# Two chunks per PSUM bank, a reordered front, and a shorter token stage in a graph-and-attention kernel

## The chip, the cores and the metric

The kernel runs on one NeuronCore of a Trainium2 chip. The metric is the device time of one execution in microseconds (us). All arithmetic is float32.

## The reference

The input is a matrix `x` of 12,500 rows and 256 columns, and a list of 212,500 edges sorted by destination, each with a source row, a destination row and one of 8 types. Two layers are added to `x`:

- A relational graph layer. With `h = layernorm(x)`, every edge sends `h[src] @ weight[type]` to its destination. The sum over a node's edges, divided by their number, and `h @ sl_w.T + sl_b` are added to `x`.
- A slice attention. With `y = layernorm(x)`, each of 8 heads forms 64 softmax weights per row from `y`, sums the rows into 64 tokens by these weights, lets the tokens attend to each other, and gives each row its weighted mixture of the results through `W_out`.

## The kernel before

The rows are padded to 98 tiles of 128. The edges are padded to 98 x 17 chunks of 128, so 17 chunks belong to each tile's share of the edge list. Seven tiles make a turn, and there are 14 turns. The program has four blocks one behind the other, with a barrier of all engines between them.

**The front** (`prepare`). SP issues every load and store in the order written. Per turn `i`, VectorE takes the statistics of seven tiles (`bn_stats`, `bn_aggr`, L398 to L405), ScalarE the square root (L457), VectorE the reciprocal and shift, ScalarE writes the normalised rows `hn` (L467), and SP stores them to `table` in DRAM. `x_t` holds three turns of `x`. In the first seven turns (`EDGE_TURNS`) SP also loads integer lists of the edges (`raw`: destination, type, source, and the destinations shifted by one, from which the order is checked), ScalarE converts them (L445), VectorE computes keys (L343 to L351), TensorE transposes them, ScalarE copies them out (`srcs`, `keys`). `raw` is a single buffer: SP issues the next turn's lists when this turn's have been converted. At turn 7 VectorE judges the lists (`judge`), and the start offsets go through DRAM (`starts`, `start_row`). The last row of each relation weight is subtracted from the others: `w_last` holds that row broadcast to 128 partitions by a DMA, and VectorE subtracts at turns 8 and 9 (L416). Five small products fold the slice weights into `wxs` and `bfull` (`fold(0)` to `fold(4)`) at turns 8 to 12; TensorE's part of the last is L526 and L527, 32 products. ScalarE clears the accumulator `acc` plane by plane behind each turn (L474).

**The main pass** (`main_pass`). GpSimd gathers each chunk's 128 source rows from `table` with one indirect DMA (L1113), into one of 17 buffers; a buffer may be refilled when the chunk that used it one tile ago has been multiplied (semaphore `summed`). TensorE multiplies the rows with a one-hot matrix `spot` over type and place (L1286: per chunk two products of 96 columns, each in two passes), into one of `BANKS` = 3 PSUM banks. VectorE adds the result to `acc` at the chunk's offset (L1209, semaphore `added`) and builds `spot` for the next tile in four batches (L1189). Between the chunks of one tile, TensorE, VectorE and ScalarE do the steps of three earlier tiles at fixed places `S_...` of a 51-step schedule: the product of `acc` with the relation weights (L1301), layernorm, logits, softmax (L735 to L754), the running sums (L759) and the token products (L848). Each engine first loads a flag and branches to this path, or to a general one that is not taken here. The slices and the new `x` go to `mid` in DRAM.

**The token stage** (`token_stage`) is a chain of small products and VectorE steps. SP meanwhile issues 9 weight loads and `KEPT` = 42 loads of tiles of `mid` into `sl` (L1397). TensorE has filler products (`keep`, L1448) between the steps.

**The output pass** (`output_pass`) has per tile eight product passes on TensorE (L1533), a bias addition on GpSimd (L1522) and an addition on VectorE (L1551); SP loads the remaining tiles of `mid` into freed buffers, ScalarE's queue stores the result.

## Time and profile before

| | us |
|---|---|
| median of 3 runs | 2523.21 |
| range of the runs | 2520.03 to 2523.46 |
| the profiled execution's own time | 2520.91 |
| its span in the trace | 2519.2 |
| front, start to release of the barrier | 0 to 132.5 |
| main pass | to 2303.8 |
| token stage | to 2345.2 |
| output pass | to 2519.2 |

The profile gives busy times per engine, the share of the granted TensorE clock, groups of instructions by source line, and what ended each idle time. Times in the rows below are microseconds from the span's start unless marked as ns.

### The profile page before, as it was taken

The numbers are of one execution on the slowest core, as the hardware profiler recorded it, in microseconds if no ns is written. First come the engines' busy times: TensorE is split into PE (matmuls) and PEld (weight loads), VectorE is DVE, ScalarE is ACT, GpSimd is POOL, SyncE is SP. The second block draws the span as 40 slices with busy tenths as digits, with TensorE's granted clock in tenths as the row PEclk, the third lists the DMA queues.
The fourth block names the chain that finished last, engine by engine and source line by source line (L and its number), as shares of the span: only waits on it lengthen the run. The fifth ranks groups of instructions, "written<-read, shape, count | busy, mean of one in ns | idle before, by whom it ended". The sixth has DMA issues, their size and how long they took to land. (4 is left out here: it accounts for less than half of the span.)

```text
span 2519.2 us, 50477 instructions
## 1 busy us (share of the span) xinstructions
PE 2275.1 (90%) x13306; PEld 1967.6 (78%) x13306; DVE 1335.9 (53%) x3689; ACT 696.5 (28%) x2400; POOL 1681.0 (67%) x1797
## 2 busy tenths in 40 slices
PE   1368999999999999999999999999999999998999
PEld 0257888888878888888888878888888888886788
DVE  5635555555555555555555555555555555552222
ACT  5602222323323323232233323332232233221000
POOL 0067777777777777777777777777777777750730
PEclk9999999999999999999999999999999999998999
DMA  8833444444444444444444444444444444444982
GB/s 255 256 119 114 128 133 135 137 135 136 137 137 135 136 130 137 133 135 135 136 137 137 136 138 136 137 131 135 132 135 137 136 137 137 137 109 157 354 278 76
DMA packets 169181, 372.18 MB, mean 148 GB/s; under 512 B 38098, under 2 KB 86363, under 8 KB 168861
## 3 DMA queue, kind: packets, MB, share of 16 engines
q0 software_dynamic: 79968, 218.47, 30.4%
q1 hardware_dynamic: 74781, 137.09, 16.4%
q10 hardware_dynamic: 14112, 12.85, 1.5%
q8 instruction: 140, 2.29, 0.4%
q14 instruction: 180, 1.47, 0.2%
HBM read 304.04 MB, written 64.23 MB: 146 GB/s over the span
## 5 line engine op out<-in xcount | busy, mean ns | idle before, releaser
L1113 POOL DMA_INDIRECT a_rows<-table,a_idx x1666 | 1607.4, 965 | 511.4 <-issue 359.4
L1286 PE MATMUL ap_chunk<-a_spot,a_rows 128*128 128x96 f32 x6664 | 928.2, 278 | 137.0 <-DVE acc L1209 67.6
L1286 PEld LDWEIGHTS ap_chunk<-a_spot,a_rows 128*128 128x128 f32 x6664 | 879.1, 195 | 211.1 <-issue 76.0
L1209 DVE TENSOR_TENSOR acc<-acc,ap_chunk 128x192 f32 x1666 | 586.4, 352 | 767.1 <-PE ap_chunk L1286 700.2
L1301 PE MATMUL ap_acc<-w_sb,acc 128*128 128x257 f32 x3136 | 773.5, 390 | 0.0
L1301 PEld LDWEIGHTS ap_acc<-w_sb,acc 128*128 128x128 f32 x3136 | 576.5, 194 | 69.5
L785 ACT ACTIVATE s_ex<-s_lg,s_least 128x64 f32<-128x64 f32 x776 | 258.7, 334 | 155.7 <-DVE s_least L739 155.7
L776 ACT ACTIVATE s_hT<-sp_x 128x256 f32<-128x256 f32 x98 | 37.6, 384 | 712.8 <-PE sp_x L817 712.8
L1189 DVE TENSOR_TENSOR a_spot<-a_count,keys 128x384 f32<-128x384 f32 (+1 forms) x392 | 226.0, 577 | 1.1 <-issue 1.1
L848 PEld LDWEIGHTS sp_tok<-s_xn,s_sw 128*128 128x128 f32 x784 | 149.8, 191 | 64.4 <-issue 45.4
L848 PE MATMUL sp_tok<-s_xn,s_sw 128*128 128x256 f32 x784 | 187.1, 382 | 2.9 <-DVE s_sw L754 2.9
L841 PE MATMUL sp_lg<-wxs,s_xT 128*128 128x512 f32 x392 | 187.5, 601 | 0.0
L771 ACT ACTIVATE s_xT<-sp_x 128x256 f32<-128x256 f32 x98 | 37.7, 384 | 518.7 <-PE sp_x L829 507.5
L1533 PE MATMUL op_o<-mix,o_sl 128*128 128x256 f32 x784 | 171.1, 382 | 4.3 <-PEq L1386 4.3
L1139 ACT ACTIVATE acc<-acc 128x2048 f32<-128x2048 f32 x91 | 172.6, 1897 | 7.2 <-DVE s_deg L705 7.2
L1533 PEld LDWEIGHTS op_o<-mix,o_sl 128*128 128x128 f32 x784 | 150.1, 192 | 25.1 <-issue 4.4
L1522 POOL TENSOR_TENSOR o_sl<-o_sl,o_bo 128x256 f32<-128x256 f32 x98 | 68.5, 739 | 129.4 <-POOLq L1386 93.5
L785 ACT ACTIVATION_READ_ACCUMULATOR s_ex<-s_lg,s_least 128x1 f32 x776 | 144.8, 187 | 0.0
L1551 DVE TENSOR_TENSOR o_ot<-op_o,o_sl 128x256 f32<-128x256 f32 x98 | 41.6, 425 | 134.8 <-PE op_o L1533 132.2
L841 PEld LDWEIGHTS sp_lg<-wxs,s_xT 128*128 128x128 f32 x392 | 67.6, 192 | 47.4 <-issue 47.1
L822 PE MATMUL sp_x<-slT,s_hT 128*128 128x256 f32 x392 | 104.3, 389 | 0.0
L1092 POOL IOTA a_count<- 128x128 f32 x1 | 0.2, 237 | 125.1 <-POOLq L99 125.1
(167 smaller groups left out, 1259.3 us busy)
## 6 DMA issues: line engine op xcount, KB each, us to landing
mid<-s_sx SPq DMA_DIRECT2D x98, 384.0 KB
o_sl<-mid SPq DMA_DIRECT2D x98, 384.0 KB, 6.2
a_rows<-table,a_idx POOLq DMA_INDIRECT x1666
p_x<-in_x SPq DMA_DIRECT2D x14, 896.0 KB
table<-p_hn SPq DMA_DIRECT2D x14, 896.0 KB, 8.3
s_bs<-in_x SPq DMA_DIRECT2D x98, 128.0 KB
s_hrow<-table SPq DMA_DIRECT2D x98, 128.0 KB
out<-o_ot ACTq DMA_DIRECT2D x98, 128.0 KB, 4.1
```

Source lines behind the costliest of these rows:

```text
L785: e = nc.scalar.activation(to_ex[:, h * G:(h + 1) * G], from_lg[:, h * G:(h + 1) * G], ACT.Exp, scale=-1.0, bias=from_least[:, h:h + 1], a ...
L822: e = nc.tensor.matmul(p_x[:, 0:D], hT[:, h, :], slT[:, h, :], start=(h == 0), stop=(h == DH - 1))
L841: e = nc.tensor.matmul(p_lg[:, :], xT[:, h, :], wxs[:, h, :], start=(h == 0), stop=(h == DH - 1))
L848: e = nc.tensor.matmul(p_tok[:, j, :], sw[:, j * P:(j + 1) * P], xn[:, k, :], start=(isinstance(t, int) and t == 0 and j % 2 == 0), stop=F ...
L1113: pool.indirect_dma_start(out=rows[:, c, :], out_offset=None, in_=table, in_offset=bass.IndirectOffsetOnAxis(ap=idx[:, k, c:c + 1], axis=0 ...
L1139: nc.scalar.activation(acc[:, :, slot(k)], acc[:, :, slot(k)], ACT.Copy, scale=0.0).then_inc(cleared, 1)
L1189: nc.vector.tensor_tensor(spot[:, c0:c1, :], count[:, 0:KEYS].rearrange("p (a n) -> p a n", a=1).to_broadcast((P, c1 - c0, KEYS)), keys[:, ...
L1209: nc.vector.tensor_tensor(a, a, p_chunk[:, c % BANKS, 0:KW].rearrange("p (a l) -> p a l", l=LOC), ALU.add).then_inc(added, 1)
L1286: e = nc.tensor.matmul(p_chunk[:, c % BANKS, h * KEYS:(h + 1) * KEYS], rows[:, c, h * P:(h + 1) * P], spot[:, c, :], start=True, stop=True)
L1301: e = nc.tensor.matmul(p_acc[:, 0:MW], acc[:, a, slot(k)], w_sb[:, a // R, a % R, 0:MW], start=(a == 0), stop=(a == PLANES - 1))
L1522: nc.gpsimd.tensor_tensor(x1, x1, bo[:, :], ALU.add).then_inc(xb_ok, 1)
L1533: m = nc.tensor.matmul(p_o[:, t % RING_O, 0:D], sl[:, k, j * P:(j + 1) * P], mix[:, j, :], start=(j == 0), stop=(j == 3))
```

## The change

Six edits, all in one version.

1. **PSUM.** Two chunks share a bank of `p_chunk`, at columns 0 and 192 (`KW` = 192), so three banks hold six chunks. `summed` counts pairs (9 per tile, the last with one chunk). VectorE waits for a pair before it adds its first half; TensorE waits for `added` before the first half only.
2. **Lists.** Three lists instead of four, `raw` with two buffers, issued two turns ahead; the order is checked within a row of 128 by comparing neighbours. `x_t` has four buffers. The store of a turn's `hn` is issued before the next loads. The small per-turn tiles (`mv`, `var`, `std`, `rstd`, `shift`) have two buffers.
3. **Last rows.** `w_last` is one row on one partition. TensorE broadcasts it with products of a column of ones into `p_fold`, VectorE subtracts it out of PSUM in four halves, two each at turns 7 and 8. The relation weights are loaded at turns 5 and 6 instead of 4 and 5. The folds move one turn back relative to `FOLD_AT`, which is one smaller, so `fold(0)` is still at turn 8.
4. **Clearing.** ScalarE clears six planes and VectorE four before the first turn; ScalarE clears the other six at turns 8 to 13.
5. **First gathers.** The 17 gathers of tile 0 are issued before the flag is loaded and the branch is taken.
6. **Slice loads.** 14 loads of `mid` (`SOON`) are issued in the token stage; the output pass issues the rest, waiting for a freed buffer only from tile 42 on.

```diff
-    XR = 3
+    XR = 4
-    raw = sb(scope, "p_raw", [MC, 4, 2, P], I32)
+    raw = sb(scope, "p_raw", [MC, 2, 3, 2, P], I32)
-    w_last = sb(scope, "p_w_last", [P, R, D])
+    w_last = sb(scope, "p_w_last", [1, R, D])
-    FOLD_AT = EDGE_TURNS + 1
+    FOLD_AT = EDGE_TURNS
+    CLEARED = 6
...
             for i in range(TURNS):
-                if i + 1 < EDGE_TURNS:
-                    load_edges(i + 1)
+                store_table(i)
                 if i + XR < TURNS:
                     load_x(i + XR)
-                store_table(i)
+                if i + 2 < EDGE_TURNS:
+                    load_edges(i + 2)
...
+            def last_rows(n):
+
+                dve.wait_ge(last_ps, n + 1)
+                if n == 0:
+                    dve.wait_ge(rel_in, 16 * DH)
+                    dve.wait_ge(ones_col, 2)
+                for h in range(DH):
+                    w = w_sb[:, h, n * R // 2:(n + 1) * R // 2, 0:D]
+                    nc.vector.tensor_tensor(w, w, p_fold[:, :, :].rearrange("p a (b d) -> p (a b) d", d=D), ALU.subtract).then_inc(rel_ok, 1)
...
+                if i in (FOLD_AT, FOLD_AT + 1):
+                    last_rows(i - FOLD_AT)
+                if FOLD_AT + 1 <= i <= FOLD_AT + 1 + 2 * DH:
+                    fold(i - FOLD_AT - 1)
...
+            for a in range(CLEARED):
+                clear(a)
             for i in range(TURNS):
+                deviation(i)
                 if i < EDGE_TURNS:
                     convert(i)
-                deviation(i)
                 centred(i)
...
+            pe.wait_ge(last_in, 16)
+            for n in range(2):
+                if n:
+                    pe.wait_ge(rel_ok, DH)
+                for a in range(2):
+                    r = n * R // 2 + 2 * a
+                    e = nc.tensor.matmul(p_fold[:, a, :], ones[0:1, :], w_last[0:1, r:r + 2, :].rearrange("p r d -> p (r d)"), start=True, stop=True)
+                e.then_inc(last_ps, 1)
+
+            pe.wait_ge(rel_ok, 2 * DH)
             pe.wait_ge(w_in, 16 * SMALL)
...
+            for c in range(CPT):
+                pool.indirect_dma_start(
+                    out=rows[:, c, :], out_offset=None, in_=table,
+                    in_offset=bass.IndirectOffsetOnAxis(ap=idx[:, 0, c:c + 1], axis=0),
+                ).then_inc(gathered[c], 16)
             general = pool.value_load(flag[0:1, 0:1], min_val=0, max_val=1)
             with pool.If(general == 0):
...
-                            if not (first and k == 0):
-
-                                pool.wait_ge(summed, (p - 1) * CPT + c + 1)
-                                pool.sem_inc(passed, 1)
+                            if first and k == 0:
+                                continue
+
+                            pool.wait_ge(summed, (p - 1) * PAIRS + c // 2 + 1)
+                            pool.sem_inc(passed, 1)
...
-                    dve.wait_ge(summed, q + 1)
+                    if c % 2 == 0:
+                        dve.wait_ge(summed, p * PAIRS + c // 2 + 1)
...
-                    back = BANKS if c >= BANKS else min(b for b in range(1, CPT) if (c - b) % CPT % BANKS == c % BANKS)
-                    if not (first and k == 0 and c < BANKS):
-                        pe.wait_ge(added, q - back + 1)
+                    pair, half = divmod(c, 2)
+                    if half == 0 and not (first and k == 0 and pair < BANKS):
+
+                        pe.wait_ge(added, p * CPT + 2 * (pair - BANKS + 1) if pair >= BANKS
+                                   else (p - 1) * CPT + min(2 * (pair - BANKS + 1 + PAIRS), CPT))
...
-                    e.then_inc(summed, 1)
+                    if half or c == CPT - 1:
+                        e.then_inc(summed, 1)
...
-            for k in range(KEPT):
+            for k in range(SOON):
                 sp.dma_start(sl[:, k, :], mid[k * P:(k + 1) * P, :]).then_inc(sl_in[k], 16)
...
-            for t in range(KEPT, TILES):
+            for t in range(SOON, TILES):
                 k = t % KEPT
-
-                sp.wait_ge(o_ps, t - KEPT + 1)
-                sp.wait_ge(ot_ok, t - KEPT + 1)
+                if t >= KEPT:
+
+                    sp.wait_ge(o_ps, t - KEPT + 1)
+                    sp.wait_ge(ot_ok, t - KEPT + 1)
```

## Rows read from the trace of the kernel before

**Rows 1.** The page: busy time of each engine, share of the span, instructions.

```profile
PE 2275.1 (90%) x13306; PEld 1967.6 (78%) x13306; DVE 1335.9 (53%) x3689; ACT 696.5 (28%) x2400; POOL 1681.0 (67%) x1797
```

**Rows 2.** Waits over the span: engine and line, releaser, total us, times, longest us.

```profile
PE ap_chunk L1286 <- DVE acc L1209: 67.6, 97, 1.3
POOL a_rows L1113 <- PE ap_chunk L1286: 148.6, 488, 0.3
```

**Rows 3.** The gathers' line, 400 to 2200 us: count, duration in ns min/median/max.

```profile
L1113 POOL DMA_INDIRECT a_rows<-table,a_idx x1419: 942/946/1482, 399.5 to 2199.1; - x178
```

**Rows 4.** Timeline: start us, us, engine, line, names, [idle before]; first and last gather.

```profile
137.33 1.17 POOL L1113 DMA_INDIRECT a_rows<-table,a_idx  x1 [4.21 <-issue]
...
2250.95 0.95 POOL L1113 DMA_INDIRECT a_rows<-table,a_idx  x1 [0.30 <-issue]
```

**Rows 5.** Stretch by engine: from:to, length, busy us (x count), PEclk, DMA share, GB/s.

```profile
1000.00:1600.00 600.00, 568.43 (x3456) 495.94 (x3455) 343.89 (x930) 179.60 (x644) 456.05 (x473) 0.99 0.46 136
```

**Rows 6.** Timeline: a long gather, and VectorE beside it.

```profile
1215.53 0.55 DVE L1189 TENSOR_TENSOR a_spot<-a_count,keys 128x384 f32<-128x384 f32 x1
1215.60 1.30 POOL L1113 DMA_INDIRECT a_rows<-table,a_idx  x1 [0.30 <-PE ap_chunk L1286]
```

**Rows 7.** Timeline: the front, turns 0, 6 and 7 to 13 in excerpts.

```profile
13.02 3.54 ACT L467 ACTIVATE p_hn<-p_x,p_shift,p_rstd 128x255 f32<-128x255 f32 x7 [0.47 <-DVE p_shift L423]
70.72 1.06 ACT L445 ACTIVATE p_rows<-p_raw 119x1024 f32<-119x1024 int32 x1 [5.55 <-DMA p_raw<-in_dst]
72.34 3.54 ACT L467 ACTIVATE p_hn<-p_x,p_shift,p_rstd 128x255 f32<-128x255 f32 x7 [0.47 <-DVE p_shift L423]
82.75 0.94 ACT L474 ACTIVATE acc<-ones 128x896 f32<-128x896 f32 x1
87.89 2.29 DVE L416 TENSOR_TENSOR w_sb<-w_sb,p_w_last 128x2048 f32<-128x2048 f32 x1 [5.51 <-DMA p_w_last<-in_w_rel]
91.55 2.37 DVE L398 BATCH_NORM_STATS2 p_stats<-p_x 128x6 f32<-128x256 f32 x7
108.83 0.69 DVE L393 TENSOR_TENSOR wxs<-pp_small,s_rtmp 128x512 f32<-128x512 f32 x1
119.49 0.69 DVE L389 TENSOR_TENSOR bfull<-pp_fold,s_rtmp 128x512 f32<-128x512 f32 x1 [0.28 <-PE pp_fold L527]
```

**Rows 8.** Stretches of the front, columns as in rows 5.

```profile
52.00:88.00 36.00, 4.61 (x20) 3.17 (x19) 18.13 (x97) 20.96 (x43) 0.00 (x0) 1.00 0.91 286
72.00:92.00 20.00, 3.08 (x14) 2.39 (x14) 14.08 (x63) 11.78 (x24) 0.00 (x0) 1.00 0.93 322
```

**Rows 9.** DMA issues of the front: count, KB each, us to landing.

```profile
p_x<-in_x SPq DMA_DIRECT2D x14, 896.0 KB
w_sb<-in_w_rel SPq DMA_DIRECT2D x2, 1024.0 KB, 11.2
p_raw<-in_src SPq DMA_DIRECT2D x7, 119.0 KB
```

**Rows 10.** Timeline: GpSimd and VectorE behind the barrier of the front.

```profile
132.55 0.24 POOL L1092 IOTA a_count<- 128x128 f32 x1 [125.13 <-POOLq L99]
132.93 0.18 POOL L1098 TENSOR_SCALAR_AFFINE_SELECT s_real<-s_real 128x1 f32<-128x1 f32 x1
134.25 2.06 DVE L1189 TENSOR_TENSOR a_spot<-a_count,keys 128x480 f32<-128x480 f32 x4 [1.05 <-issue]
```

**Rows 11.** Timeline: the end of the token stage.

```profile
2339.66 5.21 SPq L1397 DMA_DIRECT2D o_sl<-mid  x5
2339.75 1.28 PE L1448 MATMUL tp_b<-ident 128*128 128x128 f32 x10
2345.31 4.95 PE L1533 MATMUL op_o<-mix,o_sl 128*128 128x256 f32 x14 [4.28 <-PEq L1386]
```

**Rows 12.** The first 5 us of the output pass, columns as in rows 5.

```profile
2345.00:2350.00 5.00, 4.69 (x14) 3.92 (x15) 0.42 (x1) 0.00 (x0) 4.63 (x7) 0.66 1.03 402
```

**Rows 13.** The chain that ended last: start us, us, engine, names, line, count.

```profile
2345.31 171.15 PE op_o L1533 x784
```

More of the change, by code:

```diff
@@ L42 @@
 BANKS = 3
+PAIRS = -(-CPT // 2)
+assert PAIRS % BANKS == 0 and 2 * KW <= 512
 BACK = 2
@@ L201, in prepare @@
     table_out = [sem(f"table_out{b}") for b in range(2)]
-    raw_in = sem("raw_in")
+    raw_in = [sem(f"raw_in{b}") for b in range(2)]
     rows_ok = sem("rows_ok")
@@ L244, in load_edges @@
             def load_edges(e):
-                if e:
-                    sp.wait_ge(rows_ok, e)
-                for n, (a, shift) in enumerate(((dst, 0), (typ, 0), (src, 0), (dst, 1))):
-                    sp.dma_start(raw[:, n, :, :], edges(a, e, shift)).then_inc(raw_in, 16)
+                if e >= 2:
+                    sp.wait_ge(rows_ok, e - 1)
+                for n, a in enumerate((dst, typ, src)):
+                    sp.dma_start(raw[:, e % 2, n, :, :], edges(a, e)).then_inc(raw_in[e % 2], 16)
             def store_table(i):
@@ L270, in _ @@
                 if i == 2:
+                    sp.dma_start(w_last[:, :, :], w_rel[:, D - 1:D, :].rearrange("r a n -> a r n")).then_inc(last_in, 16)
                     for h in range(DH):
@@ L400, in _ @@
                 dve.wait_ge(stats_ok, i + 1)
+                if i >= 2:
+                    dve.wait_ge(shift_ok, i - 1)
+                    dve.wait_ge(std_ok, i - 1)
                 for k in range(TPT):
-                    e = nc.vector.bn_aggr(mv[:, k, :], stats[:, k, :])
+                    e = nc.vector.bn_aggr(mv[:, b, k, :], stats[:, k, :])
                 e.then_inc(mv_ok, 1)
                 dve.wait_ge(mv_ok, i + 1)
-                nc.vector.tensor_scalar(var[:, :], mv[:, :, 1], EPS, None, ALU.add).then_inc(var_ok, 1)
+                nc.vector.tensor_scalar(var[:, b, :], mv[:, b, :, 1], EPS, None, ALU.add).then_inc(var_ok, 1)
+                dve.wait_ge(std_ok, i + 1)
+                if i >= 2:
+                    dve.wait_ge(hn_ok, i - 1)
+                nc.vector.reciprocal(rstd[:, b, :], std[:, b, :]).then_inc(rstd_ok, 1)
+                dve.wait_ge(rstd_ok, i + 1)
+                nc.vector.scalar_tensor_tensor(out=shift[:, b, :], in0=mv[:, b, :, 0], scalar=-1.0, in1=rstd[:, b, :],
+                                               op0=ALU.mult, op1=ALU.mult).then_inc(shift_ok, 1)
+                if i < EDGE_TURNS:
+                    edge_turn(i)
                 if i == 1:
@@ L1231, in turn @@
                                 tile_dve(dve, turn_, at_, off + c)
-                            add(q, c, at[0], first and k == 0 and c == 0)
+                            add(p, c, at[0], first and k == 0 and c == 0)
                             for n, (c0, c1) in enumerate(BATCH):
```

102 lines of the change are left out of this document (49 added, 53 removed).

## The prediction

> **What bounds the kernel now.** I read the busy shares first, then the waits, then the one line that carries each stage, and last the places where one stage hands over to the next.
>
> The page shows TensorE at 90% and GpSimd at 67% [rows 1]. That looks like a TensorE kernel, and the waits seem to invite edit 1: TensorE waits 67.6 us in 97 places for VectorE's addition, which frees a PSUM bank [rows 2]. The line of the gathers says otherwise. Its median is 0.946 us, and the idle time between two gathers is 0.30 us, which the waits give as the longest that GpSimd ever had behind TensorE (488 times, longest 0.3) [rows 2, 3]. So GpSimd is never held up by a buffer. The proof is its pace: the first gather starts at 137.33, the last (the 1666th) at 2250.95, which is 2113.6 us for 1665 steps [rows 4]; at 0.946 + 0.30 = 1.25 us each these need 2081 us. GpSimd works or dispatches in 98.5% of the main pass, and the 67% on the page leaves out the dispatch and the other stages. TensorE in the same pass is busy 568.43 of 600 us, 94.7% [rows 5]: it follows the gathers and has 5.3%, about 1.1 us of a tile's 21.6, to spare. The 67.6 us lie inside that spare time.
>
> The missing 32.5 us (2113.6 less 2081) are long gathers. One took 1.30 us where 0.946 is the median; it was dispatched 0.07 us after VectorE had begun a 0.55 us build of `spot` [rows 6]. It is longer by 0.35, and it ends 0.8 us behind the build's end, nearly a whole gather: it did its work after the build.
>
> The front is bound by two things in turn. In turns 0 to 6 it is a round trip: the lists are loaded only when the last ones are converted, and ScalarE waits 5.55 us for them in turn 6 [rows 7], while the DMA engines move 286 GB/s on average from 52 to 88 us [rows 8]. From turn 8 it is a chain on VectorE and TensorE: `w_last` lands at 87.89 (VectorE waits 5.51 us), and from there the subtraction, the folds and TensorE's 32 small products lead to `bfull`, which starts at 119.49 after a wait for TensorE; one more turn follows, and the barrier opens at 132.55 [rows 7, 10]. The token stage ends with SP: the loads of `mid` are issued until 2344.87, while TensorE's fillers end at 2341.03; TensorE then stands still for 4.28 us [rows 11]. The output pass is TensorE without a gap [rows 13].
>
> **Edit 1, two chunks per bank: 0 us.** It removes waits from TensorE, which is not what ends last. It adds up to one gather period (1.25 us) to VectorE's wait for the first of a pair. Queued behind that wait are the second addition, the next build and the steps of earlier tiles, and for these TensorE may wait. Cover is the 1.1 us a tile from rows 5, plus what the 67.6 us give back (0.7 us a tile). GpSimd's own wait becomes coarser by one chunk, in a ring of 17 buffers (21 us) in which it never met the end (rows 2). Ends: the whole 67.6 us gained, if the gathers weren't the bound, and 98 times one period less the 1.8 us of cover, which is nothing. What the edit does shift is when VectorE's builds and softmax steps fall against the gathers. These collisions cost 32.5 us, 0.33 us a tile. Without any the pass would be 32.5 us shorter; one more of 0.35 us in each tile would make it 34 us longer. The nearest row is the kernel's own average, so I take no change, plus or minus 8.
>
> The Trainium skill ("SBUF — State Buffer", section "Who interferes with whom") says that a VectorE instruction with two SBUF inputs contends with a GpSimd instruction that reads SBUF, and that whichever came second blocks fully. The trace agrees (1.30 us in rows 6).
>
> **Edits 2 to 4, the front: -8 us.** First what the lists give. Up to the second half of `w_rel`, SP now issues eleven loads of `x` and seven stores of `table` of 896 KB, 21 lists of 119 KB, two halves of 1024 KB [rows 9] and 0.8 MB of small weights: 16.5 + 2.6 + 2.1 + 0.8 = 22.0 MB. With two turns of lists ahead the queue hardly runs dry. About 4.5 MB, all that is issued before turn 0 is done (13.02 + 3.54, rows 7), are through by 17 us; the other 17.5 at 300 GB/s (between the 286 of the loaded stretch and the 322 of the best one, rows 8) take 58 us, so the half lands at 75. Compute keeps pace: in turn 6 ScalarE needs 5.2 us from the arrival of the lists to the last row (70.72 to 75.88), and VectorE is busy 18.13 of 36 us [rows 7, 8]. Turn 6's lists end the first 16.2 MB, so they land near 17 + 11.7/0.30 = 56, and its rows are ready at about 62 instead of 75.9.
>
> `last_rows(0)` in turn 7 waits for that half on VectorE. Queued behind it are the statistics of turn 8, then `hn` of turn 8 on ScalarE and the store on SP; they all wait till 75. From there I count as before from 87.89: then `wxs` (fold 3) ended at 109.52, 21.6 us later. The new chain has the same arithmetic (four halves of 2.29/2 us out of PSUM instead of two of 2.29), but begins one turn earlier and therefore carries one turn's statistics, reciprocal and shift more, which is 2.37 us for L398 and, an estimate, 1.7 for the small ones (0.47 between root and rows, the rest for aggregation, variance and root): 4.1. Another 0.6 are an estimate for TensorE's products of the last rows, at VectorE's 0.69 for as many columns. So fold 3 ends at 75 + 26.3 = 101.3. Behind it nothing changes: 32 products, `bfull`, a turn, the store, the barrier: 23.0 us (109.52 to 132.55). The barrier opens at 124.3, and 8 us are gained. That the store, rather than ScalarE's clears, ends the front holds in both: edit 4 takes 0.94 us from the end of ScalarE's queue, which is not last (the store's landing is); the early clears lie in the time before the first `x` (ScalarE normalises only from 13.02), and bring turn 0 forward by at most 2 us, which the DMA queue takes up again. VectorE's four memsets lie before the first `x` too. The 4-byte store of `starts` stays at turn 8 and may delay the queue as before; with four `x` buffers less hangs on it.
> Ends: lands at 64 if only compute limited turns 0 to 6 (gain 19), and no gain at all if the lists take as long as now.
>
> **Edit 5, first gathers: -1 us.** Behind the barrier GpSimd's last small instruction ends at 133.11 and the first gather starts at 137.33 [rows 4, 10]. VectorE, released with it, loads its flag, branches and starts building at 134.25, so load and branch cost about 1.1 us. The other 3.1 us belong either to the branch or to the first gather itself (which takes 1.17 instead of 0.946). In the first case the edit gains 4.2, in the second only 1.1, since the pause comes along. Nothing is gained if the load and branch reappear behind the 17th gather, because gather 18 is what the pass hangs on. VectorE's branch had no such pause, so the pause is more likely the gather's. I take 1.
>
> The Trainium skill ("GPSIMD Engine Reference", section "2.1 Instruction dispatch") tells of an invisible pause of about 6 us on the first call of a freshly loaded routine. By it, the gap goes with the gather, and edit 5 is again worth 1; the trace has 4.2 us in all, less than its figure.
>
> **Edit 6, slice loads: -5.5 us.** SP issued the last five loads in 5.21 us, about one per us; with 28 fewer it is through before 2330. The barrier then waits for TensorE (2341.03) instead of SP (2344.87): 3.8 us. The granted clock was 0.66 in the first 5 us of the output pass [rows 12], its lower level (1.2 GHz) following the 4.28 us in which TensorE stood still: the first 14 product passes took 4.95 us, eight of them at twice the later pace, 3.45 us instead of 1.73. With a gap of about 0.4 us that should not come: 1.7 more. The other 28 loads now start in the output pass. At one per us they outrun TensorE, which uses a tile per 1.73 us (171.15 less 1.7, over 98, rows 13) and has 14 tiles (24 us) in hand, so they stay hidden. If they didn't, TensorE would stand still once more at tile 14, and at worst all that was gained would go.
>
> **Sum.** 0 - 8 - 1 - 5.5 = -14.5 us on the profiled execution's 2520.91, that is 2506.4. Its span is 2519.2, with 1.7 us around it, and it lies 2.3 us below the median of the runs (2523.21). I predict 2507.
>
> **Rivals.**
> - *The banks are the bound after all* (3%): 67.6 us more, 2439. For it speaks only rows 2; against it the gathers' unbroken pace.
> - *The collisions get worse* (8%): TensorE and VectorE, freed of the banks, follow the landings of the gathers more closely, so that a build or a softmax step falls on the start of a gather in every tile. One more of 0.35 us per tile adds 34 us: 2541. It decides over faster or slower from 0.15 us a tile on (14.5/98). For it: a fixed pace on both sides keeps a bad phase. Against it: nothing in the edit aims VectorE at the gathers' starts.
> - *The collisions go away* (7%): 2507 less 25, 2482.
> - *The front gives nothing* (12%): DMA was at 91% there, and the chain behind `w_rel` is one turn longer; with the first gathers eaten by the later branch and the clock falling all the same, 3.8 us remain: 2517 to 2519.
> - *The front gives 19 us* (8%): 2496.
> - *As predicted* (62%): 2507, its own range 2497 to 2517.
>
> Noise of this kernel is about 0.2%, 5 us. Faster by more: 62 + 3 + 7 + 8 = 80%. Slower: 8%. Within: 12%. The range of 2488 to 2525 leaves out the first rival, the worst collisions and the best third.
>
> **What the trace would show.** The gathers' first start near 128 and the last 2114 us later; if the distance is much below 2081, their pace was not fixed. TensorE's waits for L1209 gone, and as much idle time for the rows instead. ScalarE's wait for the lists gone by turn 3, the second half of `w_rel` landing near 75, the barrier near 124. A gap under 1 us between token stage and output pass, and a granted clock near 1 in its first 5 us. Wrong would be a main pass that changes by over 15 us, or a barrier outside 113 to 132.

## The result, and the profile after

The changed kernel takes 2550.1 us (median of 4 runs, 2546.5 to 2553.0), the kernel before in the same session 2523.3 (4 runs, 2520.0 to 2524.1). The ratio is 1.0105, with a 95% interval of 1.0084 to 1.0126: the change makes it slower by 26.8 us, median against median. I had predicted 2507, and the range up to 2525 did not hold the result.

The page of the changed kernel, against [rows 1], and its line of the gathers, against [rows 3] (busy us, mean ns of one, then idle time before them):

```profile
span 2549.2 us, 48378 instructions
...
PE 2279.6 (89%) x13314; PEld 1976.4 (78%) x13314; DVE 1320.5 (52%) x3695; ACT 691.8 (27%) x2396; POOL 1676.8 (66%) x1797
...
L1157 POOL DMA_INDIRECT a_rows<-table,a_idx x1649 | 1584.6, 961 | 543.8 <-issue 400.5
```

No engine has much more work than before: TensorE is busy 4.5 us longer (its weight loads 8.8), all others less. The gathers are even a little shorter (mean 961 ns), but the idle time between them has grown. The timeline gives the first gather, the last one, and the last addition:

```profile
127.64 1.17 POOL L1139 DMA_INDIRECT a_rows<-table,a_idx  x1 [0.37 <-issue]
...
2277.02 0.95 POOL L1157 DMA_INDIRECT a_rows<-table,a_idx  x1 [0.30 <-issue]
...
2292.73 0.34 DVE L1255 TENSOR_TENSOR acc<-acc,ap_chunk 128x192 f32 x1
```

So the spans differ by 30.0 us (2549.2 less 2519.2), and this is where they lie, the kernel before in brackets: the first gather starts at 127.64 (137.33 in [rows 4]), 9.7 us gained; the gathers take 2149.4 us from the first to the last start (2113.6), 35.8 lost; the last addition starts 15.7 us behind the last gather (6.0), 9.7 lost; from there to the token stage 47.0 (46.9); the token stage takes 37.3 (41.4), 4.1 gained; the output pass 172.2 (173.9), 1.7 gained. The front and the token stage did nearly what was forecast. The main pass ate three times as much.

The waits of the changed kernel (us in total, times, longest), against [rows 2]:

```profile
PE sp_x L864 <- DVE s_xn L761: 119.7, 95, 4.5
...
PE ap_chunk L1335 <- DVE acc L1255: 20.6, 13, 2.1
...
DVE s_mv L756 <- issue: 79.3, 73, 5.4
...
DVE s_inv L777 <- issue: 18.9, 15, 2.2
...
POOL a_rows L1157 <- PE ap_chunk L1335: 131.1, 318, 2.8
```

Three things are to be seen. TensorE's wait for the banks has shrunk from 67.6 to 20.6 us, as intended, and a larger one has come: 119.7 us in 95 places for `xn`, the normalised rows of the slice attention. GpSimd, never held by TensorE for more than 0.3 us before, is now held for up to 2.8. And VectorE has pauses that the profile can't put down to any semaphore ("issue"), some of them 5.4 us long.

**Where the wait for `xn` comes from.** One place of many, in the middle of a tile (start, duration, engine and line, idle time before and who ended it):

```profile
1015.21 1.02 PE L1335 MATMUL ap_chunk<-a_spot,a_rows 128*128 128x96 f32 x8
...
1015.92 0.35 DVE L1255 TENSOR_TENSOR acc<-acc,ap_chunk 128x192 f32 x1 [1.11 <-PE ap_chunk L1335]
...
1016.19 0.65 DVE L1233 TENSOR_TENSOR a_spot<-a_count,keys 128x480 f32<-128x480 f32 x1
...
1016.76 0.41 DVE L761 TENSOR_SCALAR s_xn<-s_sx,s_mv,s_dev 128x256 f32<-128x256 f32 x1
...
1017.31 0.41 PE L864 MATMUL sp_x<-ident,s_xn 128*128 128x128 f32 x2 [1.08 <-DVE s_xn L761]
```

The addition of chunk 4 waits for the pair (4, 5). Queued behind it on VectorE are a build and `s_xn`; TensorE's next item after chunk 6 is the transpose of `xn`. So TensorE stands still for about 1.1 us in every tile. That is the spare time which I had booked as cover.

**Where the backlog comes from.** I measure it as the start of an addition less the start of its gather, mean over a tile's 17. In both kernels it steps up at one place: where VectorE and TensorE jump back to the loop's start (turns 0, 1 and 13 are written out, turns 2 to 12 are a loop, so there are ten jumps). Before, the first two jumps add 2.8 us each, and the six tiles behind a jump take 1.8 and later all of it back; the backlog stays at 5 to 10. In the changed kernel the same jumps add 6.3 and 1.2 come back, and from turn 5 on the backlog lies at 16 to 23 us. That is the ring: 17 buffers at 1.25 us are 21 us, and then GpSimd must wait. The jump at the start of turn 8:

```profile
1368.46 0.18 DVE L756 BATCH_NORM_AGGREGATE s_mv<-s_stats 128x2 f32<-128x6 f32 x1 [3.79 <-issue]
...
1371.20 0.20 DVE L777 RECIPROCAL s_inv<-s_tot 128x8 f32<-128x8 f32 x1 [2.15 <-issue]
...
1374.64 0.41 DVE L761 TENSOR_SCALAR s_xn<-s_sx,s_mv,s_dev 128x256 f32<-128x256 f32 x1
...
1375.20 0.66 PE L864 MATMUL sp_x<-ident,s_xn 128*128 128x128 f32 x2 [2.77 <-DVE s_xn L761]
```

VectorE issues nothing for 3.8 us, then again nothing for 2.15. It is late with `xn`, and TensorE waits 2.8 us for it. Taken over the ten jumps, these two pauses are 6.1 us a jump in the changed kernel and 4.2 in the kernel before.

**What the clock adds.** TensorE's granted clock falls behind most of these standstills. Twenty microseconds across this jump, of the changed kernel, then of the kernel before, whose jump into turn 8 is the only one of its ten that kept the full clock (columns as in [rows 5]):

```profile
1365.00:1385.00 20.00, 16.39 (x79) 13.74 (x79) 6.25 (x17) 0.88 (x3) 12.91 (x13) 0.83 0.39 111
...
1354.00:1374.00 20.00, 18.71 (x115) 16.14 (x114) 9.77 (x26) 3.66 (x19) 15.40 (x16) 1.00 0.42 123
```

Between the first gather and the last addition the clock is at its lower level (1.2 GHz) for 44 us in the kernel before and for 79 in the changed one, and work done there takes about twice as long (in e11, below, eight products take 3.79 us instead of 1.93). So a standstill costs more than its length. The clock alone doesn't decide, though: below, e3 and e4 have 68 and 75 us at the lower level and keep a small backlog, e2 has 31 and fills the ring.

### The profile page after: what moved, and what is told of

It reads as the page before. It is cut to its first block and busy times, and to the rows that moved or that the text cites. A ratio compares the mean times of both kernels' runs of the same rounds, so it can differ in the third digit from the quotient of the medians.

```text
span 2549.2 us, 48378 instructions
## 1 busy us (share of the span) xinstructions
PE 2279.6 (89%) x13314; PEld 1976.4 (78%) x13314; DVE 1320.5 (52%) x3695; ACT 691.8 (27%) x2396; POOL 1676.8 (66%) x1797
## 3 DMA queue, kind: packets, MB, share of 16 engines
q8 instruction: 131, 2.15, 0.3%
## 5 line engine op out<-in xcount | busy, mean ns | idle before, releaser
L1157 POOL DMA_INDIRECT a_rows<-table,a_idx x1649 | 1584.6, 961 | 543.8 <-issue 400.5
L1335 PE MATMUL ap_chunk<-a_spot,a_rows 128*128 128x96 f32 x6664 | 889.6, 278 | 57.9 <-DMA a_rows<-table,a_idx 29.4
L864 PE MATMUL sp_x<-ident,s_xn 128*128 128x128 f32 x196 | 42.3, 300 | 119.8 <-DVE s_xn L761 119.7
L864 PEld LDWEIGHTS sp_x<-ident,s_xn 128*128 128x128 f32 x196 | 20.6, 146 | 133.2 <-issue 133.0
L876 PEld LDWEIGHTS sp_lg<-wxs,s_xT 128*128 128x128 f32 x392 | 67.6, 192 | 47.4 <-issue 47.1
```

What stands on the lines that cost most here:

```text
L864: e = nc.tensor.transpose(p_x[:, h * P:(h + 1) * P], xn[:, k, h * P:(h + 1) * P], ident[:, :])
L876: e = nc.tensor.matmul(p_lg[:, :], xT[:, h, :], wxs[:, h, :], start=(h == 0), stop=(h == DH - 1))
L1157: pool.indirect_dma_start(out=rows[:, c, :], out_offset=None, in_=table, in_offset=bass.IndirectOffsetOnAxis(ap=idx[:, k, c:c + 1], axis=0 ...
L1335: e = nc.tensor.matmul(p_chunk[:, pair % BANKS, at:at + KEYS], rows[:, c, h * P:(h + 1) * P], spot[:, c, :], start=True, stop=True)
```

## The experiments

Each kernel was timed against the kernel before in its own session, whose medians were 2528.1, 2522.1, 2525.0, 2522.3 and 2521.9; so ratios are compared, not times. The last two columns are worked out from the traces: the backlog's step at the first two jumps back, and the distance from first to last gather. A backlog that has hit the ring is marked R. Both columns come from one profiled execution each, which need not lie at the median: e1's (2522.9 us) and e14's (2501.2) were the fastest of theirs, e7's (2519.7) and e11's (2546.3) the slowest.

| kernel | ratio, 95% interval | step | distance |
|---|---|---|---|
| before | 1 | 2.8 | 2113.6 |
| changed | 1.0105 (1.0084 to 1.0126) | 6.3 R | 2149.4 |
| e1 | 1.0024 (1.0009 to 1.0039) | 6.7 R | 2129.5 |
| e2 | 1.0047 (1.0030 to 1.0065) | 3.4 R | 2121.6 |
| e3 | 0.9965 (0.9953 to 0.9977) | 4.2 | 2119.6 |
| e4 | 0.9956 (0.9937 to 0.9974) | 3.5 | 2121.1 |
| e5 | 0.9959 (0.9942 to 0.9976) | -0.2 | 2122.8 |
| e6 | 0.9980 (0.9965 to 0.9995) | -1.1 | 2120.6 |
| e7 | 0.9952 (0.9927 to 0.9977) | 3.5 | 2133.4 |
| e8 | 1.0057 (1.0035 to 1.0080) | 6.0 R | 2128.6 |
| e9 | 1.0110 (1.0088 to 1.0133) | 5.4 R | 2145.8 |
| e10 | 0.9949 (0.9932 to 0.9967) | 3.5 | 2124.2 |
| e11 | 1.0065 (1.0042 to 1.0088) | 6.3 R | 2132.3 |
| e12 | 0.9976 (0.9963 to 0.9990) | 3.5 | 2114.7 |
| e13 | 1.0143 (1.0123 to 1.0163) | 5.9 R | 2155.2 |
| e14 | 0.9947 (0.9927 to 0.9966) | 3.2 | 2109.5 |
| e15 | 0.9967 (0.9952 to 0.9982) | -0.4 | 2117.0 |
| e16 | 1.0101 (1.0072 to 1.0130) | 5.1 R | 2149.6 |
| e17 | 0.9960 (0.9947 to 0.9974) | 2.6 | 2124.9 |
| e18 | 1.0005 (0.9993 to 1.0018) | 1.9 | 2128.5 |

**First round: the pairs alone, undone, and two cures.** My theory then was that the wait for `xn` alone makes TensorE the bound.

e1, edit 1 undone:

```diff
-                    if c % 2 == 0:
-                        dve.wait_ge(summed, p * PAIRS + c // 2 + 1)
+                    dve.wait_ge(summed, p * CPT + c + 1)
-                    part = p_chunk[:, c // 2 % BANKS, c % 2 * KW:(c % 2 + 1) * KW]
+                    part = p_chunk[:, c % BANKS, 0:KW]
...
```

> The changed kernel with only edit 1 undone: one chunk per PSUM bank, signalled and added by itself. Theory (VectorE's wait for a pair delays the normalisation of xn behind a build, TensorE waits for it at every tile and becomes the bound): the 119.7 us wait of PE L864 for DVE L761 is back to almost nothing, the gathers run from 127.6 over 2113 to 2115 us, the time is 2504 to 2510 us. Rival (the first gathers outside the branch or the front set off the longer main pass): the gathers still take 2140 us or more and the time is above 2535.

Measured: 2531.3 us, slower than before; neither the forecast nor the rival held. The wait for `xn` is gone (4.5 us, once), and yet the backlog climbs to 20. A new line stands in TensorE's waits:

```profile
PE ap_chunk L1331 <- DVE acc L1254: 61.1, 85, 1.3
...
PE ap_acc L1346 <- issue: 23.7, 10, 3.3
```

Ten pauses, one for each jump, ahead of the first matmul of the messages. TensorE's program of the main pass doesn't differ there from the kernel before, so the front's edits must have brought it (e8, below). This theory could not explain it.

e2, the kernel before with edit 1 alone (the diff of e1 the other way round).

> The kernel before with only edit 1: two chunks per PSUM bank. Theory: the first gather starts at 137.3 as before, the wait for xn at L864's counterpart is some 115 to 125 us, the last gather comes 2145 to 2155 us after the first and the last additions lag 14 to 17 us behind; time 2562 to 2572 us. Rival (edit 1 needs the front's edits to cost anything): 2515 to 2530.

Measured: 2538.4, ratio 1.0047, between the two forecasts: 12 us lost and not 45. The wait for `xn` is there in full (114.0 us, 96 times), but the jumps add only 3.4 us each, and the ring is full only from turn 9 on. So the same wait costs 12 us here and much more in the changed kernel; it is not the whole cause.

e3 moves one step on VectorE ahead of the addition that waits for the pair, e4 moves TensorE's reader one chunk back:

```diff
-    S_DEG, S_XS, S_STATS, S_AGGR, S_STD, S_XN = 14, 15, 16, 17, 18, 22
+    S_DEG, S_XS, S_STATS, S_AGGR, S_STD, S_XN = 14, 15, 16, 17, 18, 21
```

```diff
-    S_XT, S_XTC, S_LG, S_ADD, S_MIN, S_EXP = 23, 24, 26, 28, 29, 30
+    S_XT, S_XTC, S_LG, S_ADD, S_MIN, S_EXP = 24, 25, 27, 28, 29, 30
```

> The changed kernel with the normalisation step S_XN moved from 22 to 21, so that VectorE does it ahead of the addition that waits for the pair (4, 5) and of the build. Theory: the wait of PE for xn goes below 20 us, TensorE has its spare time back, the gathers take 2113 to 2120 us, time 2504 to 2512 us. Rival 1 (GpSimd's coarser wait for a pair's rows is what stretches the gathers): no change in the gathers' distance, 2545 to 2553. Rival 2 (the stalls at the loop's turns grew by themselves): also 2540 or more.

> The changed kernel with TensorE's transposes of xn one chunk later (S_XT 23 to 24, its copy 24 to 25, the logits 26 to 27); VectorE's order is untouched. Theory: the wait for xn falls by a chunk's time on TensorE (about 1.2 us a tile, most of it), the time is 2505 to 2520 us. Rivals 1 and 2 of the run before this one (GpSimd's wait for pairs, the loop's turns): 2543 to 2553.

Measured: 2517.7 (6 us above its forecast) and 2518.0, both faster than before (0.9965 and 0.9956). The wait falls to 15.1 and 6.1 us, and the backlog recovers after each jump (it steps up by 4.2 and 3.5, and falls by as much). So the place of `xn` behind the pair's wait is a necessary part of the loss: one step moved by one chunk is worth 35 us. GpSimd's coarser wait, left in both, shows no cost.

**Second round: the jumps.** e5 writes all 14 turns out for TensorE and VectorE, e6 does the same on top of e3:

```diff
-                several(pe, TURNS, turn, 2)
+                written_out(pe, TURNS, turn)
...
-                several(dve, TURNS, turn, 2)
+                written_out(dve, TURNS, turn)
```

> The changed kernel (two chunks a bank) with the 14 turns of the main pass written out on TensorE and VectorE, so that these two engines jump back nowhere. Theory (the backlog comes from the pauses of TensorE and VectorE at each jump back, which TensorE can't make good because the wait for xn took its spare time): the additions stay 7 to 8 us behind the gathers to the end, the gathers take 2113 to 2122 us, time 2500 to 2512 us, while the wait for xn stays at 100 us or more. Rival (the wait for xn alone makes TensorE slower than GpSimd): the backlog grows as before, 2540 or more. A third case: code without a jump pauses as often as code with one, 2530 or more with other pauses in the list of waits.

> The changed kernel with xn normalised one step earlier and the turns written out on TensorE and VectorE. Theory: GpSimd alone bounds the main pass, additions 6 to 7 us behind throughout, gathers 2108 to 2118 us, time 2500 to 2510 us, against 2517.7 for the early step alone. Rival (collisions of gathers with VectorE's work set the rest): no gain, 2514 to 2520.

Measured: e5 takes 2510.2 us, ratio 0.9959, 37 us less than the changed kernel, with the wait for `xn` still at 111.3 us. Its backlog stays at 7.3 to 11 from turn 1 on. So that wait by itself makes nothing late; it does so only together with the jumps. e6 is 2519.8, a miss: with neither cause it is not faster than e5 but slower. Its gathers are as long as e5's and its distance 2 us shorter; its token stage took 44.1 us in the profiled execution (below), which says nothing sure of its other runs.

e7 is e1 with 24 idle instructions ahead of TensorE's loop; they only move its code:

```diff
+                for _ in range(24):
+                    pe.sem_inc(passed, 1)
                 several(pe, TURNS, turn, 2)
```

> The changed kernel with edit 1 undone (one chunk a bank) and 24 semaphore increments added on TensorE ahead of the loop, which do nothing but move the place of its code. Theory (TensorE's second pause in each turn, 2.4 us ahead of the messages' matmul and 10 times in the kernel with edit 1 undone, hangs on where the loop's code lies): that pause is gone or elsewhere and the time differs from 2531 by 5 us or more. Rival (it is a wait of the program that the trace shows wrongly): 23 us of it as before and 2528 to 2534.

Measured: 2512.2 (0.9952) against e1's 1.0024. The line of TensorE's pauses ahead of the messages is gone, the jump costs 3.5 us instead of 6.7, the backlog never passes 10.3. The traces don't show the 18 us between the medians, though. In the two profiled executions, e1's fastest and e7's slowest, the stretch from first gather to last addition is 3.8 us longer in e7 (2142.5 against 2138.7), whose gathers take 7.2 us more. So the gain of e7 rests on the medians; the pair e8 and e12, below, shows it in the traces too (the same stretch is 2139.0 us in e8 and 2122.3 in e12).

e8 is the kernel before with edits 2 to 4 alone (e1 with `SOON` = 42 and the first gathers inside the branch).

> The kernel before with only edits 2 to 4 (the front): one chunk a bank, the first tile's gathers inside the branch, 42 slice loads. By the prediction's sum 2512 to 2516 us. By the theory that the moved code brings a second pause at each turn: the first gather starts at 131 to 132, the gathers take 2125 to 2132 us instead of 2113.6, time 2528 to 2537 us.

Measured: 2539.0, ratio 1.0057, 14 us slower, where the prediction's sum had 8 us gained. The front itself did get shorter; the pause ahead of the messages (22.2 us, 9 times) took it and more.

**Third round: does the place of the code alone do it?** e11 is the cleanest run of this study: the kernel before, and nothing but 18 idle increments on TensorE ahead of the loop. e12 is e8 with 24 of them.

> The kernel before with 18 idle semaphore increments on TensorE ahead of the loop, about as many instructions as the front's edits add on TensorE, and nothing else. Theory (the place of TensorE's code brings the second pause, and with it the backlog of the kernel with the front alone): the pause ahead of the messages' matmul appears 9 or 10 times with 20 us or more, the backlog grows to 14 to 20 us, the time is 2530 to 2545 us. Rival (it needs something else of the front's edits): 2520 to 2527 and no such row.

> The kernel before with edits 2 to 4 (the front) and 24 idle increments on TensorE ahead of the loop. Theory: TensorE's second pause of e8 is gone, the additions stay 5 to 10 us behind, and the front's gain of about 5 us shows: 2514 to 2522 us. Rival (something else in the front's edits slows the main pass): 2532 to 2540 as e8.

Measured: e11 takes 2542.5 us, ratio 1.0065, 16 us slower for 18 instructions that take no time. e12 is back at 0.9976 (2517.1), from e8's 1.0057. Here is the jump into turn 8, first in the kernel before:

```profile
1353.74 1.13 PE L1286 MATMUL ap_chunk<-a_spot,a_rows 128*128 128x96 f32 x8 [2.35 <-DVE a_spot L1189]
...
1354.70 1.93 PE L1301 MATMUL ap_acc<-w_sb,acc 128*128 128x257 f32 x8
...
1357.21 0.18 DVE L721 BATCH_NORM_AGGREGATE s_mv<-s_stats 128x2 f32<-128x6 f32 x1 [4.14 <-issue]
...
1357.92 1.57 PE L1286 MATMUL ap_chunk<-a_spot,a_rows 128*128 128x96 f32 x12 [1.29 <-DVE acc L1209]
```

and then in e11, where the clock is at its lower level while the messages run, so that the same eight products take 3.79 us instead of 1.93 (at a jump of the kernel before with the lower level, at 1204.25, they take 3.69):

```profile
1365.87 1.13 PE L1286 MATMUL ap_chunk<-a_spot,a_rows 128*128 128x96 f32 x8 [2.53 <-DVE a_spot L1189]
...
1369.00 0.18 DVE L721 BATCH_NORM_AGGREGATE s_mv<-s_stats 128x2 f32<-128x6 f32 x1 [3.98 <-issue]
...
1369.77 3.79 PE L1301 MATMUL ap_acc<-w_sb,acc 128*128 128x257 f32 x8 [2.77 <-DVE acc L1209]
```

In the kernel before, TensorE uses VectorE's own pause (4.14 us) for the first part of the messages. In e11 it stands still in that time and does the messages after it, when VectorE is already waiting for products. The profile puts this one down to VectorE's addition; but the additions that the messages need are those of the tile before, done ahead of VectorE's pause. It is TensorE's own pause, which e1 shows as "issue".

The Trainium skill ("Runtime: NRT & Kernel Launch", section "Instruction fetch mechanics") says that a taken branch to code outside the two blocks held by an engine forces a fetch before execution goes on, and that crossing a block's end in straight code is mostly hidden. The first agrees with the pauses of 2.3 to 6.5 us at each jump and with their going when the turns are written out; a block's end shortly behind the jump's target would also explain why 18 instructions bring a second pause and 24 more take it away. The traces have something to say on it: the page counts the DMA packets of kind `instruction`, and those of queue q8, 16 KB each, are TensorE's, for writing out TensorE's turns takes their bunches away. In the main passes of e13 and e15 they come some 21 us apart, never closer than 9. With TensorE's loop they bunch at the jumps, as these counts across the jump into turn 8 (1349 to 1362 us of the kernel before) and for 13 us of e15 show (packets, MB, share):

```profile
q8 instruction: 3, 0.05, 1.4%
...
q8 instruction: 1, 0.02, 0.5%
```

The first packet of the bunch lands 1.9 us before TensorE starts again, in both kernels (at 1351.9 before 1353.74, at 1364.0 before 1365.87). The second lands at 1356.4 in the kernel before, while the messages already run, and at 1368.2 in e11, where they start 1.6 us later. So a fetch goes with each of TensorE's pauses; that the pause is the wait for it is the likely reading, but no run shows it.

e9 moves VectorE's code in the changed kernel in the same way, e10 both engines' code on top of e3:

> The changed kernel with 24 semaphore increments added on VectorE ahead of the loop, which do nothing but move its code. Theory (the backlog of the changed kernel grows by 6 us at each jump back because VectorE pauses a second time, ahead of s_inv, 15 times and 18.9 us in all, on top of the wait for xn): that pause is gone or elsewhere, the backlog grows by about 3 us a turn as with edit 1 alone, the time is 2515 to 2535 us. Rival (the second pause of VectorE is a consequence of the pairs and not of the place of the code, or costs nothing): 2545 to 2553.

> The changed kernel with xn normalised one step earlier and 24 idle increments ahead of the loop on VectorE and on TensorE. Theory: no wait for xn and one pause per engine and turn, additions 6 to 11 us behind, gathers bound by GpSimd and its collisions, 2505 to 2517 us. Rival (a second pause falls on the new place): 2520 or more.

Measured: e9 takes 2551.8 us, no gain, and the theory falls for this shift. Its lines say why:

```profile
DVE s_mv L756 <- issue: 96.1, 76, 6.5
...
DVE s_inv L777 <- issue: 3.3, 13, 0.8
```

The second pause has merged into the first: 96.1 + 3.3 = 99.4 us, against 79.3 + 18.9 = 98.2 in the changed kernel. These totals hold some 60 short pauses away from the jumps as well; at the jumps alone it is 5.8 us each in e9, 6.1 in the changed kernel, 3.9 in e2 and 4.2 in the kernel before. e10 takes 2512.3 (0.9949), by which shift or step was not separated.

**Fourth round: whose jump it is.** In the changed kernel, e13 writes out the turns of TensorE alone, e14 of VectorE alone, e16 moves TensorE's code by 24 instructions; e15 is e1 with both written out.

> The changed kernel with only TensorE's 14 turns written out. If TensorE's pause at the jump is what the pairs can't make good: additions 7 to 9 us behind, 2508 to 2520 us. If VectorE's 4 to 5 us pause at its jump is the larger part: the backlog still grows by 3 us or more a turn, 2530 to 2550 us.

> The changed kernel with only VectorE's 14 turns written out. If VectorE's pause at its jump is what delays the pairs: 2510 to 2525 us and no growth of the backlog. If TensorE's own pauses are: 2535 to 2550 us.

> The changed kernel with 24 idle increments on TensorE ahead of the loop. The pairs' kernel shows no pause of TensorE ahead of the messages as e1 does; by the theory (xn's wait and VectorE's pause make its backlog) moving TensorE's code changes little: 2540 to 2555 us. Rival (TensorE's place counts here too, hidden in its other waits): 2510 to 2530 us.

> The changed kernel with edit 1 undone and the turns written out on TensorE and VectorE: neither cause of backlog is left. Theory: additions 4.5 to 6.5 us behind throughout, first gather at 127 to 129, token stage and output as in the changed kernel, 2500 to 2512 us. Rival (collisions grow when the backlog is small, as 55.8 us of longer gathers in e7 hint): 2512 to 2520 us.

Measured: e13 2556.9 and e16 2552.9, both as slow as the changed kernel or slower; e14 2508.0, ratio 0.9947. For e13 and e14 the sides came out as forecast, each some us beyond its range. With pairs it is VectorE's pause at the jump that fills the ring; writing out or moving TensorE's code gains nothing as long as that pause is there. e14's waits and gathers:

```profile
PE sp_x L870 <- DVE s_xn L767: 114.9, 96, 4.5
...
DVE s_inv L783 <- issue: 20.5, 48, 0.8
...
L1163 POOL DMA_INDIRECT a_rows<-table,a_idx x1649 | 1586.7, 962 | 502.3 <-issue 384.4 <-PE ap_chunk L1341 108.5 <-ACT a_idx L1182 9.4
```

TensorE waits as long as ever for `xn`, but the backlog stays between 8 and 14: TensorE's own jump still adds to it (4.7 and 1.8 us at the first two), and the ring is never full. The gathers run at their own pace, 2109.5 us, and the clock is at its lower level for 14 us only. e15 gives 0.9967 (2514.8 us), above the theory's range and in the rival's: with both causes gone it is not faster than e14.

The last two ask whether the wait for `xn`, or the pairs, are worth anything without VectorE's jump. e17 is e1 with VectorE written out and 24 idle increments on TensorE, e18 is e3 with VectorE written out.

> The changed kernel with edit 1 undone, VectorE's turns written out, TensorE's kept as a loop with 24 idle increments ahead of it. Theory (VectorE's pause at the jump feeds the backlog with and without pairs, TensorE's second pause is moved away): additions 4.5 to 7 us behind with no step at the turns, 2500 to 2512 us. If the pairs are worth something by themselves (rival), it is 4 us or more slower than the 2508 of the pairs with VectorE written out.

> The changed kernel with xn one step earlier and only VectorE's turns written out. Theory: no wait for xn and no pause at VectorE's jump: 2500 to 2510 us, additions 6 to 8 us behind, against 2508.0 with the wait for xn left in. Rival (with the backlog small GpSimd's collisions grow and take the gain back): 2510 to 2518, the gathers' distance above 2115 us.

Measured: e17 0.9960, e18 1.0005. The intervals of e17 and e14 overlap (the medians are 4.3 us apart), so a worth of the pairs by themselves is not shown. But e18, with one wait less than e14, is 15 us slower than e14 (0.9947), and both intervals are clear of each other. The rival expected a loss through the collisions, though a smaller one (2510 to 2518), and e18's line of gathers bears it out:

```profile
L1163 POOL DMA_INDIRECT a_rows<-table,a_idx x1649 | 1605.6, 974 | 502.4 <-issue 420.4 <-PE ap_chunk L1341 75.0 <-ACT a_idx L1182 7.0
```

The idle time is the same to 0.1 us, the gathers themselves take 18.9 us more, and 19.0 is the difference of the distances (e14's execution was its fastest; the medians are 14.0 apart). The traces show which gathers these are. Those dispatched while VectorE ran a build, `s_sw` or `s_sw_sum`, each with two inputs in SBUF, took together 26.8 us more than 946 ns apiece in e14 and 44.8 in e18. Those dispatched during an addition, which has one input in PSUM, took 0.5 and 1.2 us more, though there are over 500 of them. So the collisions are real, but a small backlog doesn't explain their number: the mean gather is 961 to 965 ns in the changed kernel, e14, the kernel before and e12, of which the last two have a small backlog, and 968 to 976 in e3, e7, e18 and also in e1, whose ring is full. What sets the number stays open; no run sets the phase between the two engines on purpose.

**The token stage** is the same code in all kernels with 14 loads, but not the same time. Windows from its first step to the output pass (us, then busy time of PE, PEld, DVE, ACT and POOL, granted clock, DMA share, GB/s), of the changed kernel, of e13 and of e16:

```profile
2339.75:2377.00 37.25, 36.96 (x230) 26.67 (x230) 13.58 (x18) 0.63 (x1) 0.00 (x0) 0.81 0.51 181
```

```profile
2347.30:2379.80 32.50, 32.18 (x231) 24.20 (x231) 13.55 (x18) 0.63 (x1) 0.00 (x0) 0.94 0.60 208
```

```profile
2339.90:2384.00 44.10, 43.20 (x230) 30.60 (x231) 13.74 (x18) 0.63 (x1) 0.00 (x0) 0.69 0.44 154
```

TensorE is busy nearly throughout in all three, and 11.6 us lie between the second and the third: the granted clock, a mean of time at its lower level (1.2 GHz) and at its full one (2.4 GHz), is 0.94 and 0.69. Why the lower level is granted for longer in one execution than in another I can't say from the rows. Single executions of one kernel scatter by more than I had allowed for: e5's ten runs lie between 2503.3 and 2520.6.

## Why the prediction was wrong

**Edit 1, put at 0.** This step failed, and at one sentence: the bound of "98 times one period less the 1.8 us of cover, which is nothing". The waiting instruction and what is queued behind it were named rightly (the second addition, the next build, the steps of earlier tiles); the cover was not there. A mean of 1.1 us a tile was no idle reserve but what TensorE needs to make good the jumps, ten times some 3 us. Part of it was not even spare: the 600 us of [rows 5] hold four jumps, and between two jumps (1364 to 1500 us) TensorE idles for 5.5 of 136 us, about 0.9 a tile. The wait for `xn` took it (1.1 us a tile) and VectorE's pause reached TensorE through it (2.8 us in one piece). Alone the edit costs 12 us (e2). With the rest of the change it costs more: the changed kernel is 20 us slower than e1, whose own backlog is full as well, and 39 us slower than e7 (2523 times the difference of the ratios). Why it costs so much less alone is only partly explained: VectorE stands still for 6.1 us at each jump of the changed kernel and for 3.9 in e2, with 79 us against 31 at the lower clock behind it, and a single shift of the code (e9) did not shorten the pause. That stays open.

I had also argued that GpSimd "never met the end" of its ring. True of [rows 2], but it says nothing of the distance to the end. The trace of the kernel before held both facts, a backlog that steps up at the jumps (2.8 us at the first two) and an "issue" of 4.14 us ahead of `s_mv`; the mean over 600 us hid them.

**Edits 2 to 4, put at -8.** Part right, and a term missing. Turn 6's lists land at 61.5 (I had 56) and its rows are ready at 65.8 (62), ScalarE still waits 4.5 us for these lists (I had that wait gone by turn 3), the last rows' subtraction starts at 77.4 when the weights land (75), `bfull` starts at 113.48, the barrier opens at 126.70 (124.3) and 5.9 us are gained. The late landing of 2.4 us is the whole difference; the chain behind it was sized rightly:

```profile
77.39 2.35 DVE L413 TENSOR_TENSOR w_sb<-w_sb,pp_fold 128x1024 f32<-128x1024 f32 x2 [7.62 <-DMA w_sb<-in_w_rel]
...
113.48 0.69 DVE L396 TENSOR_TENSOR bfull<-pp_fold,s_rtmp 128x512 f32<-128x512 f32 x1 [4.87 <-PE pp_fold L562]
...
126.70 0.24 POOL L1130 IOTA a_count<- 128x128 f32 x1 [119.28 <-POOLq L101]
```

Against [rows 7] and [rows 10]. The missing term is what the added instructions on TensorE do to the loop behind them: +14 us net with the front alone (e8), -6 once the code is moved on (e12). In e12 the front's gain is seen undisturbed, and it is about what the trace says.

**Edit 5, put at -1.** Wrong side. The first gather starts 0.94 us behind GpSimd's first instruction (126.70 to 127.64), where it was 4.8 [rows 4, 10]; so 3.9 us are gained. The pause went with the load and branch, not with the gather, which still takes 1.17 us, and it does not come back behind gather 17. My argument was that VectorE's branch had no such pause; GpSimd's had. The Trainium skill's rule on the first call ("GPSIMD Engine Reference", section "2.1 Instruction dispatch"), which I had weighed for my side, has no counterpart in these rows: the whole gap is 0.37 us.

**Edit 6, put at -5.5.** The barrier's 3.8 us came: the token stage takes 41.1 to 41.4 us in four of the five kernels with 42 loads (before, e2, e11, e12), and 37.3 to 37.9 in nine of the fifteen with 14, at about the same clock (0.83 in e12 and in the kernel before, 0.81 in the changed one); TensorE's gap is 0.3 instead of 4.28 [rows 11]. The clock's 1.7 us came as well (173.9 to 172.2 us for the output pass, at a granted clock of 1.00 in its first 5 us), but whether the gap was its cause is not settled. All sixteen traces with a gap of 0.30 us have the full clock there. Of the four with a longer gap, the kernel before (4.28 us) and e11 (3.09 us, clock 0.50, output pass 175.1) have a low one, e2 (2.57) and e12 (3.40) the full one and 172.2. The 28 loads moved to the output pass stay hidden, as forecast.

**The collisions**, put at no change plus or minus 8: in the changed kernel 6 us less (1584.6 + 17.0 of gathers, against 1607.4), in the variants up to 19 more. The size was right for the case, and the rival with the collisions worse named a real mechanism, which is not the one that struck.

**The rivals.** None had the time above 2541, and none was this one. The one for the slower side should have been "VectorE's wait for the pair delays the step that TensorE waits for": the queue behind the wait was written down, and the price stopped at a mean.

Both kernels are beaten by e14 and e10 (0.9947 and 0.9949, some 13 us faster than before). That is what the sum had promised: the first gather 9.7 us earlier and 3.8 of the token stage are 13.5. In e14 it comes through, because its main pass is no longer than before (2109.5 against 2113.6). Two errors cancel in that, which is luck: edit 5 gave 2.9 us more than forecast, the front 2.1 less.

## What to carry over

Spare time of an engine, given as a mean per tile, is cover only if nothing else draws on it: look where the backlog between two engines steps up and how fast it falls, and compare a new wait with that rate. Before a wait is made coarser, follow the queue behind the waiting instruction to the first step another engine needs, and move that step ahead of the wait (one number, 35 us here). And when a change that adds instructions ahead of a loop makes it slower, shift the code by some idle instructions before any other explanation is believed.

## What the hardware showed

- Eighteen idle semaphore increments ahead of TensorE's loop made the kernel 16 us slower (e11), 24 made e8 20 us faster (e12) and e1 18 us (e7).
- A jump back of a long loop stopped VectorE for 3.5 to 6.5 us with no semaphore that explains it, and TensorE for 2.3 to 2.7 us (e17); with the turns written out, VectorE's pauses ahead of `s_mv` and `s_inv` were at most 0.8 us (e14). Written out on TensorE alone it gained nothing (e13).
- At the jumps, instruction packets of TensorE's queue bunch; in straight code they come some 21 us apart.
- Behind such standstills TensorE's granted clock fell to its lower level: 44 us of the main pass in the kernel before, 79 in the changed one, 106 in e11, 14 in e14.
- VectorE's pauses at a jump hardly changed in sum when its code moved (6.1 and 5.8 us a jump), unlike TensorE's.
- The same token stage took 32.5, 37.3 and 44.1 us at granted clocks of 0.94, 0.81 and 0.69.
- A wait of 115 us in total, 96 times, cost nothing that shows (e14), and its removal went with a loss of 15 us (e18), through gathers 12 ns longer each: those dispatched while VectorE worked with two inputs in SBUF.
